# Small-head attention: the order of statistics and P transposes, and the order of stores and small transfers at the start

## The chip, the cores and the metric

The kernel runs on one NeuronCore of one Trainium2 chip. The metric is the device time of one execution in microseconds. Five engines work side by side, each through its own queue in program order: TensorE (PE; its weight loads are shown as PEld), VectorE (DVE), ScalarE (ACT), GpSimd (POOL) and SyncE (SP), which here only issues transfers. They wait for each other by semaphores.

## The reference, cut to what matters

A tower of four layers over x [64, 64, 128], each a gated cross-attention to a context [64, 64, 128] and a gated feed-forward part:

```python
x = x + tanh(g_xattn[0]) * L0_xattn(layernorm(x), ctx)   # one head of 128, causal
x = x + tanh(g_ffn[0])   * L0_ffn(layernorm(x))          # quantised, depthwise convolution over 3 tokens
x = x + tanh(g_xattn[1]) * L1_xattn(layernorm(x), ctx)   # 16 heads of 64
x = x + tanh(g_ffn[1])   * L1_ffn(layernorm(x))          # 8 experts, the best one
x = x + tanh(g_xattn[2]) * L2_xattn(layernorm(x), ctx)   # 16 heads of 8, biases
x = x + tanh(g_ffn[2])   * L2_ffn(layernorm(x))
x = x + tanh(g_xattn[3]) * L3_xattn(layernorm(x), ctx)   # 16 heads of 8, rotary
x = x + tanh(g_ffn[3])   * L3_ffn(layernorm(x))

# L2_xattn; L3_xattn is the same with rotated q and k and without biases
q, k, v = split_heads(x @ Wq.T + bq), split_heads(ctx @ Wk.T + bk), split_heads(ctx @ Wv.T + bv)
p = softmax(q @ k.T / sqrt(8))
out = merge_heads(p @ v) @ Wo.T + bo
```

## The kernel before

**Tiles and steps.** The 4096 tokens are 32 tiles of 128 (two sequences of 64 each). x stays on the chip as `residual`. Every layer is a software pipeline over the tiles: a layer has functions `tensor`, `scalar`, `vector` and `gpsimd`, each called once for every step g with the layer's own step s = g - start. In step s a stage with lag n works on tile s - n (`live(s, n)` says whether there is one). The order of instructions in an engine's queue is the order of these calls, written out by hand. The layers follow each other with starts of `front` (which runs the first attention a0, the first feed-forward part f0 and the second attention a1 together, steps 0 to 38 and on), then f1, a2, f2, a3, f3.

**Small heads.** a2 and a3 are both built by `small_head_attention` (L1521), with 16 heads of 8. A tile passes through: layer-norm statistics (VectorE: `bn_first` L151, `bn_second` L156, `bn_third` L163), power and normalisation (GpSimd: L170, L190), transposition of x (TensorE L198) into bank 0 (`psX`) and its copy (ScalarE L1697), the product with Wq (L1581, in a3 also L1583), its copy with scale (L1688) or, in a3, a copy (L1684) and two GpSimd operations that rotate it (L1545, L1549), the masked copies of the keys `Kd` (GpSimd L1557), the scores (TensorE L1596), maxima (VectorE L1719, two halves), differences (L1728, two halves), exponentials (ScalarE L1713, two halves), transposes of the probabilities P (TensorE L1609, two halves of four, both into bank 7, `psT`), each half copied to `PT` by ScalarE (L1673), values (TensorE L1624, the second eight products behind the second copy), reciprocal of the sums (VectorE L1749), the product `on` (L1759), its transposition (TensorE L1631) into the other half of bank 0, its copy `oT` (ScalarE L1705, L1703), the product with Wo (TensorE L1637) and the addition to the residual (VectorE L204). `transpose_p` of the second half waits until the first half has been copied out of bank 7.

**The waits around the moved lines.** The reciprocal waits for `pv_done`, the last product of values. `bn_second` has a wait of its own for `xh_done` of two tiles earlier. `x_bank_free` lets TensorE wait until ScalarE has emptied bank 0. `x_transpose` waits for `xh_done`, which GpSimd's L190 counts. On VectorE the small-head layer's step s deals with values of tile s - 6, which TensorE makes in its own step s + 1.

**The first stage.** The keys and values of a2 and a3 need only the context. `Ahead` makes them in the first stage, in chunks of four tiles (eight chunks, made in steps 2 to 9), into one of two sets of buffers in `T` and `E`. A step later GpSimd finishes the last part (L536) and SP stores the chunk, four transfers of 256 KB (`Ahead.store`, L547), after waiting for the store of the chunk before, for ScalarE's copies and for GpSimd's part:

```python
        if c >= 1:
            sp.wait_ge(self.stored, 64 * c)
        sp.wait_ge(self.copied, 3 * c + 3)
        sp.wait_ge(self.added, c + 1)
```

ScalarE's first copy of chunk c (L511) waits until chunk c - 2 has left the buffers; the first copies of a1 into `T` (L927) wait for the chunk before the last, a1's first maxima (VectorE L957) for the last. The small transfers of `Ffn0.load_beside` (L710, L711; four per step, 63 values each) bring each token's quantisation step to its neighbours; they wait for `round1`, which VectorE counts with L823 in the middle of a step, and VectorE's first operation of the next step (`tap`, L787) needs them. SP runs all this in one queue; in steps 5 to 10 there are both small transfers and a store.

Of the kernel before, what the change touches and what calls it, by code (L numbers as in the profile page):

```python
# [43 lines left out]
def live(s, lag):  # L44

    return 0 <= s - lag < NT
# [1474 lines left out]
def small_head_attention(core, k, H, name, w, rotary, gate, i, before, next_late):  # L1521
# [3 lines left out]
    S = Stream(core, name, i)  # L1525
    B = S.base
# [116 lines left out]
    def tensor(pe, s):  # L1643
        if s == 0:
            pe.wait_ge(core.filled, FILLED)
        if live(s, 7):
            transpose_p(pe, s - 7, (s - 7) % 2, 0)
        if live(s, 9):
            out_project(pe, s - 9, (s - 9) % 2)
        if live(s, 4):  # L1650
            project_q(pe, s - 4, s % 2)
        x_bank_free(pe, s)
        if live(s, 3):
            S.x_transpose(pe, s - 3, k["ident"])
        if live(s, 8):
            out_transpose(pe, s - 8, s % 2)
        if live(s, 7):
            transpose_p(pe, s - 7, (s - 7) % 2, 1)
            values(pe, s - 7, (s - 7) % 2)
        if live(s, 5):  # L1660
            scores(pe, s - 5, (s - 5) % 2)

    def scalar(act, s):
# [14 lines left out]
        if live(s, 4):  # L1678
            t, p = s - 4, s % 2
            act.wait_ge(q_done, t + 1)  # L1680
            if rotary:
                if t >= 2:
                    act.wait_ge(q_ready, t - 1)
                nc.scalar.copy(qs[p].rearrange("p n s -> p (n s)"), psQK[:, 0:2 * P]).then_inc(q_copied, 1)  # L1684
            else:
                if t >= 2:
                    act.wait_ge(s_done, 2 * t - 2)
                nc.scalar.activation(Q[p][:, :], psQK[:, 0:P], ACT.Identity, bias=k[w + "bq"][:, :],  # L1688
                                     scale=8.0 ** -0.5).then_inc(q_ready, 1)
        if live(s, 8):  # L1690
            act.wait_ge(otr_done, s - 7)
        if live(s, 3):
            t, p = s - 3, (s - 3) % 2
# [4 lines left out]
        if live(s, 8):  # L1698
# [5 lines left out]
            else:  # L1704
                nc.scalar.activation(oT[p][:, :], psX[:, P:2 * P], ACT.Identity, bias=k[w + "bv"][:, :])\  # L1705
                    .then_inc(oT_done, 1)
        if live(s, 7):
            copy_p(s - 7, (s - 7) % 2, 1)
        if live(s, 6):
            t, p = s - 6, s % 2  # L1710
            for hf in range(2):
# [21 lines left out]
    def vector(dve, s):  # L1733
# [7 lines left out]
            subtract(dve, s - 5, (s - 5) % 2, 1)  # L1741
        if live(s, 1):
            S.bn_first(dve, s - 1)
        if live(s, 6):
            t, p = s - 6, s % 2
            dve.wait_ge(pv_done, t + 1)
            if t >= 2:
                dve.wait_ge(on_done, t - 1)
            nc.vector.reciprocal(rinv[p][:, :].unsqueeze(2), o9[:, :, 8:9]).then_inc(rinv_done, 1)  # L1749
        if live(s, 1):  # L1750
            if B + s >= 3:
                dve.wait_ge(S.n.xh_done, B + s - 2)
            S.bn_second(dve, s - 1)
        if live(s, 6):
            t, p = s - 6, s % 2
            dve.wait_ge(rinv_done, t + 1)
            if t >= 2:
                dve.wait_ge(otr_done, t - 1)
            nc.vector.tensor_tensor(on[p][:, :].rearrange("p (h e) -> p h e", e=8), o9[:, :, 0:8],  # L1759
                                    rinv[p][:, :].unsqueeze(2).broadcast_to([P, NH, 8]), ALU.mult)\  # L1760
                .then_inc(on_done, 1)
        if live(s, 1):
            S.bn_third(dve, s - 1)

    layer = Layer(LAG, tensor, scalar, vector, gpsimd)
    layer.freed = {2: (sub_done, 2 * NT), 3: (sub_done, 2 * NT), 4: (q_copied if rotary else q_ready, NT), 5: (sub_done, 2 * NT), 6: (sub_done, 2 * NT),
# [305 lines left out]
def build(nc, w, out):  # L2072
    with ExitStack() as c:
# [26 lines left out]
        def _(sp):  # L2100
# [13 lines left out]
            load(2)  # L2114
            more = {2: (3, 4), 4: (5,), 6: (6,), 7: (7,)}
            for g in range(2, NT + 5):
                if g >= 5:
                    first.load_beside(sp, g - 5)
                if ahead.chunk(g, 1) is not None:
                    ahead.store(sp, ahead.chunk(g, 1))  # L2120
                for i in more.get(g, ()):
                    load(i)
                if g == 5:
# [174 lines left out]
```

## Time and profile before

| | |
|---|---|
| median of 3 runs | 1166.01 us (1165.83 to 1169.9) |
| the profiled execution | 1162.76 us |
| its span in the trace | 1161.0 us |
| mean granted TensorE clock | 0.987 of full speed |
| busy, share of the span | PE 90%, PEld 67%, DVE 73%, ACT 59%, POOL 47% |
| transfers | 31.89 MB, mean 27 GB/s; 219 and 207 GB/s in the first two fortieths |

The span is the time from the first to the last instruction of the profiled execution; a busy share is the time in which an engine had an instruction under way. TensorE's share is modelled, since its products overlap. All times below are microseconds from the start of the span. In rows of instructions the columns are start, duration, engine, line, operation, output<-inputs with partitions x elements, and how many instructions the row merges; in square brackets is the engine's idle time before it and what ended it.

### The profile page before, as it was taken

To read this page: it belongs to the slowest core of one execution; us is meant where nothing else is said; L and a number is where in the kernel's file an instruction comes from. 1 tells how busy PE (TensorE), PEld (TensorE's weight loads), DVE (VectorE), ACT (ScalarE), POOL (GpSimd) and SP (SyncE) were. 2 spreads that over 40 slices of the span, in tenths; PEclk is the share of its full clock that TensorE was granted. 3 is DMA by queue.
4 is the path that set the end of the run, shared out by engine and by line. 5 is a ranking of instruction groups with operands and counts; after the bars stand their busy time and mean duration, and the time that the engine had idled before them with its cause. 6 is when DMAs were issued, how large, how long until landed. Compare 5 with 4: busy or idle time off the path is not lost.

```text
span 1161.0 us, 31175 instructions
## 1 busy us (share of the span) xinstructions
PE 1049.7 (90%) x10548; PEld 776.6 (67%) x10580; DVE 844.9 (73%) x2787; ACT 688.5 (59%) x1704; POOL 551.1 (47%) x683
## 2 busy tenths in 40 slices
PE   5787999999999999999899978888898888889999
PEld 3455666666666666666577756666786666668887
DVE  2675888888888888854788877777687777765553
ACT  3364777777777777765344456666555666654433
POOL 2554555555555555521444455544237777721110
PEclk9998999999999999999999999999898999999999
DMA  6622200000000000000010001101000101000000
GB/s 219 207 92 73 77 1 2 2 1 2 1 2 1 2 2 2 1 1 1 14 24 1 2 3 38 35 23 38 20 2 2 38 21 38 21 2 17 21 21 25
DMA packets 44652, 31.89 MB, mean 27 GB/s; under 512 B 28241, under 2 KB 36690, under 8 KB 44114
## 3 DMA queue, kind: packets, MB, share of 16 engines
q1 hardware_dynamic: 44498, 29.90, 8.8%
q8 instruction: 88, 1.44, 0.6%
q14 instruction: 66, 0.54, 0.2%
HBM read 19.24 MB, written 10.49 MB: 26 GB/s over the span
## 4 chain that ended last, share of the span: by engine, by line
PE 42%; POOL 23%; issue 19%; DVE 8%; ACT 3%; DMA 2%; SPq 2%; POOLq 0%; DVEq 0%; ACTq 0%
PE banks L882 10%; POOL Kd L1557 5%; POOL rstd L170 5%; POOL E L986 5%; PE banks L894 5%; POOL hidd L796 4%; PE banks L1976 3%; PE banks L1954 3%; POOL xh L190 2%; PE banks L1339 2%; PE banks L1314 2%; PE banks L1318 2%; PE banks L874 2%; POOL pack_l_att L1545 2%; DVE a_ssum L976 2%
## 5 line engine op out<-in xcount | busy, mean ns | idle before, releaser
L170 POOL TENSOR_TENSOR rstd<-var,minus_half 128x1 f32<-128x1 f32 x192 | 107.0, 557 | 273.7 <-DVE var L163 273.6
L874 PE MATMUL banks<-context,AT 128*128 128x128 f32 x1024 | 131.9, 278 | 3.8 <-ACT T L927 2.9
L874 PEld LDWEIGHTS banks<-context,AT 128*128 128x128 f32 x1024 | 124.1, 194 | 4.7 <-ACT T L927 3.0
L986 POOL TENSOR_TENSOR E<-E,a_rinv 128x512 f32<-128x512 f32 x64 | 66.5, 1060 | 123.4 <-DVE a_rinv L981 123.4
L882 PE MATMUL banks<-B,context 128*64 128x512 f32 x512 | 120.2, 605 | 0.2 <-ACT pack_l_att L936 0.2
L1673 ACT COPY PT<-banks 128x512 f32<-128x512 f32 x128 | 74.9, 585 | 65.3 <-PE banks L1609 65.1
L936 ACT COPY pack_l_att<-banks 128x512 f32<-128x512 f32 x128 | 75.1, 586 | 47.1 <-PE banks L882 47.1
L927 ACT COPY T<-banks 128x512 f32<-128x512 f32 x128 | 74.8, 587 | 41.9 <-PE banks L874 36.5
L796 POOL TENSOR_TENSOR hidd<-hidd,f_u 128x512 f32<-128x512 f32 x64 | 81.7, 1277 | 34.9 <-DVE f_u L787 30.2
L198 PE MATMUL banks<-pack_first,xh 128*128 128x128 f32 x192 | 55.7, 290 | 45.7 <-POOL xh L190 35.4
L1624 PE MATMUL banks<-pack_l_att,PT 128*64 128x18 f32 x2048 | 83.3, 215 | 6.2 <-issue 0.2
L1624 PEld LDWEIGHTS banks<-pack_l_att,PT 128*64 128x64 f32 x2048 | 70.8, 138 | 23.5 <-ACT PT L1673 12.3
L1719 DVE TENSOR_REDUCE rmax<-banks 128x8 f32<-128x512 f32 x128 | 82.4, 685 | 4.8 <-PE banks L1596 4.3
L1609 PE MATMUL banks<-pack_first,E 128*128 128x128 f32 x512 | 81.9, 283 | 2.2 <-ACT PT L1673 2.0
L1728 DVE TENSOR_TENSOR E<-banks,rmax 128x512 f32<-128x512 f32 x128 | 81.7, 679 | 0.0
L957 DVE TENSOR_REDUCE a_rmax<-banks 128x8 f32<-128x512 f32 x64 | 44.1, 691 | 50.7 <-PE banks L894 45.5
L1609 PEld LDWEIGHTS banks<-pack_first,E 128*128 128x128 f32 x512 | 57.2, 142 | 28.3 <-ACT E L1713 23.1
L1713 ACT ACTIVATE E<-E 128x512 f32<-128x512 f32 x128 | 73.9, 627 | 0.4 <-DVE E L1728 0.3
L882 PEld LDWEIGHTS banks<-B,context 128*64 128x64 f32 x512 | 29.1, 135 | 66.5 <-ACT pack_l_att L936 44.8
L1557 POOL TENSOR_TENSOR Kd<-T,pack_others 128x512 f32<-128x512 f32 x64 | 66.5, 1040 | 8.2 <-DVE rmax L1719 8.2
L913 PEld LDWEIGHTS banks<-pack_l_att,PT 128*64 128x64 f32 x1024 | 58.0, 137 | 17.9 <-issue 17.9
L1749 DVE RECIPROCAL rinv<-banks 128x16 f32<-128x16 f32 x64 | 16.5, 257 | 68.7 <-PE banks L1624 68.6
(235 smaller groups left out, 2789.2 us busy)
## 6 DMA issues: line engine op xcount, KB each, us to landing
T<-kept_keys SPq DMA_DIRECT2D x16, 256.0 KB, 2.8
pack_l_att<-kept_values SPq DMA_DIRECT2D x64, 64.0 KB, 2.7
pack_others<-in_others SPq DMA_DIRECT2D x1, 2142.5 KB, 8.5
residual<-in_x SPq DMA_DIRECT2D x8, 256.0 KB, 4.9
context<-in_ctxT SPq DMA_DIRECT2D x8, 256.0 KB, 5.9
kept_keys<-T SPq DMA_DIRECT2D x8, 256.0 KB, 2.4
kept_values<-T SPq DMA_DIRECT2D x8, 256.0 KB, 2.6
kept_keys<-E SPq DMA_DIRECT2D x8, 256.0 KB, 2.4
```

The costliest lines, as they stand in the source:

```text
L170: self.nc.gpsimd.tensor_tensor(n.rstd[t % 2][:, :], n.var[t % 2][:, :], minus_half[:, :], ALU.pow).then_inc(n.rstd_done, 1)
L796: self.nc.gpsimd.tensor_tensor(h, h, other, ALU.add).then_inc(self.add_done, 1)
L874: last = self.nc.tensor.matmul(self.psM[j % 2][:, h * P:(h + 1) * P], self.k["AT"][:, 4 * j + h, :], self.core.ctx(t), start=True, stop=True)
L882: last = self.nc.tensor.matmul(self.psM[m % 2][64 * j:64 * j + 64, :], self.core.ctx(t)[:, 64 * b:64 * b + 64], self.k["B"][:, j, q4:q4 + ...
L936: self.nc.scalar.copy(self.U[t % 2][:, b, q4:q4 + 4, :].rearrange("p a b -> p (a b)"), self.psM[m % 2][:, :])\
L986: self.nc.gpsimd.tensor_tensor(ev, ev, self.rinv[t % 2][:, 8 * hf:8 * hf + 8].unsqueeze(2).broadcast_to([P, 8, SEQ]), ALU.mult).then_inc(s ...
L1557: nc.gpsimd.tensor_tensor(Kd[p][:, :, :, :], kt.rearrange("p (b k) -> p b k", b=NB).unsqueeze(2).broadcast_to([P, NB, 4, SEQ]), k["jmask"] ...
L1609: last = nc.tensor.transpose(psT[:, m * P:(m + 1) * P], E[p][:, hf, m * P:(m + 1) * P], k["ident"][:, :])
L1624: last = nc.tensor.matmul(o9[64 * b:64 * b + 64, 2 * m:2 * m + 2, :], PT[p][:, m, 64 * b:64 * b + 64], V[t // XCHUNK % 2][:, t % XCHUNK, b ...
L1673: nc.scalar.copy(PT[p][:, 4 * hf:4 * hf + 4, :].rearrange("p a b -> p (a b)"), psT[:, :])\
L1719: nc.vector.tensor_reduce(rmax[p][:, 8 * hf:8 * hf + 8].rearrange("p (g j) -> p g j", g=2), psS[hf].rearrange("p g (j k) -> p g j k", k=SE ...
L1728: nc.vector.tensor_tensor(E[p][:, hf, :].rearrange("p (g j k) -> p g j k", g=2, k=SEQ), psS[hf].rearrange("p g (j k) -> p g j k", k=SEQ), ...
```

## The change

Three things change order; no operation is added or taken away. In `small_head_attention`, VectorE's `bn_second` and `bn_third` move up to `bn_first`, ahead of the reciprocal and the product `on`; TensorE's transposes of the second half of P move ahead of `x_bank_free`, the transposition of x and `out_transpose`, and ScalarE's copy of them ahead of the copies of x and oT. In `build`, SP's store of a chunk moves ahead of `load_beside` in each step.

```diff
@@ tensor
         if live(s, 4):
             project_q(pe, s - 4, s % 2)
+        if live(s, 7):
+            transpose_p(pe, s - 7, (s - 7) % 2, 1)
         x_bank_free(pe, s)
         if live(s, 3):
             S.x_transpose(pe, s - 3, k["ident"])
         if live(s, 8):
             out_transpose(pe, s - 8, s % 2)
         if live(s, 7):
-            transpose_p(pe, s - 7, (s - 7) % 2, 1)
             values(pe, s - 7, (s - 7) % 2)
@@ scalar
+        if live(s, 7):
+            copy_p(s - 7, (s - 7) % 2, 1)
         if live(s, 8):
             act.wait_ge(otr_done, s - 7)
...
-        if live(s, 7):
-            copy_p(s - 7, (s - 7) % 2, 1)
         if live(s, 6):
             t, p = s - 6, s % 2
@@ vector
         if live(s, 1):
             S.bn_first(dve, s - 1)
+            if B + s >= 3:
+                dve.wait_ge(S.n.xh_done, B + s - 2)
+            S.bn_second(dve, s - 1)
+            S.bn_third(dve, s - 1)
         if live(s, 6):
             t, p = s - 6, s % 2
             dve.wait_ge(pv_done, t + 1)
             if t >= 2:
                 dve.wait_ge(on_done, t - 1)
             nc.vector.reciprocal(rinv[p][:, :].unsqueeze(2), o9[:, :, 8:9]).then_inc(rinv_done, 1)
-        if live(s, 1):
-            if B + s >= 3:
-                dve.wait_ge(S.n.xh_done, B + s - 2)
-            S.bn_second(dve, s - 1)
...
-        if live(s, 1):
-            S.bn_third(dve, s - 1)
@@ build, block.sync
             for g in range(2, NT + 5):
+                if ahead.chunk(g, 1) is not None:
+                    ahead.store(sp, ahead.chunk(g, 1))
                 if g >= 5:
                     first.load_beside(sp, g - 5)
-                if ahead.chunk(g, 1) is not None:
-                    ahead.store(sp, ahead.chunk(g, 1))
```

## Rows read from the trace of the kernel before

**Rows 1.** Windows, reciprocals L1749 alone: stretch, length, busy (xcount), granted clock, DMA

```profile
681.20:807.60 126.40, 6.95 (x27) 1.00 0.11 27
891.10:1016.60 125.50, 6.94 (x27) 1.00 0.11 27
807.60:819.50 11.90, 0.77 (x3) 1.00 0.19 45
819.50:825.20 5.70, 0.26 (x1) 0.66 0.01 3
```

**Rows 2.** Windows, busy (xcount) of PE, PEld, DVE, ACT, POOL, clock, DMA; a2 and a3

```profile
700.00:800.00 100.00, 81.97 (x1348) 63.48 (x1332) 76.76 (x216) 62.51 (x150) 50.48 (x65) 1.00 0.12 28
900.00:1000.00 100.00, 85.03 (x1380) 66.64 (x1376) 77.15 (x217) 64.50 (x150) 74.77 (x108) 1.00 0.12 30
```

**Rows 3.** Timeline of one step of a2, 750 to 755

```profile
750.59 0.55 PEld L1624 LDWEIGHTS banks<-pack_l_att,PT 128*64 128x64 f32 x16 [0.20 <-ACT PT L1673]
...
751.17 0.69 PE L1596 MATMUL banks<-Kd,Q 32*64 32x256 f32 x16
751.29 0.26 DVE L1749 RECIPROCAL rinv<-banks 128x16 f32<-128x16 f32 x1 [1.07 <-PE banks L1624]
751.46 0.12 DVE L156 BATCH_NORM_AGGREGATE mv<-bn 128x2 f32<-128x6 f32 x1
...
751.79 0.14 DVE L163 TENSOR_SCALAR var<-mv 128x1 f32<-128x1 f32 x1
751.79 0.66 PE L1609 MATMUL banks<-pack_first,E 128*128 128x128 f32 x4
751.93 1.29 DVE L1719 TENSOR_REDUCE rmax<-banks 128x8 f32<-128x512 f32 x2
752.01 0.56 POOL L170 TENSOR_TENSOR rstd<-var,minus_half 128x1 f32<-128x1 f32 x1 [2.19 <-DVE var L163]
...
752.53 0.58 ACT L1673 COPY PT<-banks 128x512 f32<-128x512 f32 x1 [0.95 <-PE banks L1609]
...
752.67 0.80 POOL L190 TENSOR_SCALAR xh<-residual,mv,rstd 128x128 f32<-128x128 f32 x1
...
753.73 0.30 PE L198 MATMUL banks<-pack_first,xh 128*128 128x128 f32 x1 [0.73 <-POOL xh L190]
...
753.97 0.60 PE L1609 MATMUL banks<-pack_first,E 128*128 128x128 f32 x4
...
754.59 0.28 DVE L151 BATCH_NORM_STATS2 bn<-residual 128x6 f32<-128x128 f32 x1
754.61 0.58 ACT L1673 COPY PT<-banks 128x512 f32<-128x512 f32 x1
```

**Rows 4.** Timeline of one step of a3, GpSimd's rotation and keys

```profile
958.32 0.73 POOL L1545 TENSOR_TENSOR pack_l_att<-pack_l_att,pack_others 128x256 f32<-128x256 f32 x1
...
959.54 1.04 POOL L1557 TENSOR_TENSOR Kd<-T,pack_others 128x512 f32<-128x512 f32 x1
```

**Rows 5.** Waits, 40 to 126: engine line <- awaited: total, times, longest

```profile
ACT E L511 <- DMA kept_keys<-E: 7.2, 2, 4.0
...
DVE a_rmax L957 <- DMA kept_keys<-E: 5.2, 1, 5.2
...
ACT T L927 <- DMA kept_keys<-T: 4.3, 1, 4.3
...
DVE residual L204 <- PE banks L613: 2.5, 2, 1.7
```

**Rows 6.** Timeline of a first-stage step with both kinds of transfers, 36 to 47

```profile
36.43 1.27 POOL L536 TENSOR_TENSOR T<-PT 128x512 f32<-128x512 f32 x1
...
38.32 0.90 SPq L710 DMA_DIRECT2D f_beside<-f_steps  x1
...
43.00 0.46 SPq L547 DMA_DIRECT2D kept_keys<-T  x1
...
46.12 0.69 ACT L511 ACTIVATE T<-banks,pack_ahead 128x512 f32<-128x512 f32 x1 [3.06 <-DMA kept_keys<-T]
```

**Rows 7.** Windows, all engines, the stretch behind the last store

```profile
107.90:114.80 6.90, 5.54 (x25) 5.42 (x27) 5.29 (x11) 3.56 (x11) 4.98 (x4) 0.51 0.00 0
```

More of the change, by code:

```diff
@@ L1749, in vector @@
             nc.vector.reciprocal(rinv[p][:, :].unsqueeze(2), o9[:, :, 8:9]).then_inc(rinv_done, 1)
-        if live(s, 1):
-            if B + s >= 3:
-                dve.wait_ge(S.n.xh_done, B + s - 2)
-            S.bn_second(dve, s - 1)
-        if live(s, 6):
-            t, p = s - 6, s % 2
             dve.wait_ge(rinv_done, t + 1)
```

## The prediction

> **What bounds the kernel now.** The table of the profile is read first, then the engines by stage, then one step of the stage that the change touches, then the waits of the first stage. No engine is full: in the steady part of either small-head layer VectorE is busy 77% and ScalarE 63 to 65% of the time, and TensorE's modelled 82 to 85% is not all work that must follow itself [rows 2]. The granted clock there is 1.00. So a step is set by a chain through the engines, and the reader has to find the one that closes on itself.
>
> The step length comes from the starts of the reciprocal L1749, one for each tile: 27 of them in 126.4 us in the first layer (a2) and 27 in 125.5 us in the second (a3), 4.65 us each, but at the end of a2, when no tile is left that needs statistics, 3 in 11.9 us, 3.97 each [rows 1]. A step without statistics is thus 0.68 us shorter, though all products, transposes and exponentials of its tile are still there.
>
> One step of a2 shows why [rows 3]. From start to start: second transposes of P (753.97) to their copy (754.61) 0.64; the copy to the weights of the second half of values (750.59, one step later 755.24) 0.63; these to the reciprocal (751.29) 0.70; the reciprocal to the third statistics operation L163 (751.79) 0.50; to GpSimd's power (752.01) 0.22; to GpSimd's normalisation L190 (752.67) 0.66; to the transposition of x (753.73) 1.06; to the second transposes of P (753.97) 0.24. The sum is 4.65: exactly the step. Two links exist only because of the order in a queue: L156 and L163 stand behind the reciprocal, which waits 1.07 us for values, and the second transposes of P stand behind the transposition of x, which needs GpSimd.
>
> **Part 1: the statistics.** The three operations move directly behind the two differences. Nothing is added; the `xh_done` wait in front of L156 moves with it, and now reciprocal, product `on` and the next step's maxima stand behind it, but it asks for the normalisation of two tiles earlier, which has left GpSimd a whole step before, so I cost it at 0. L163 then ends some 0.7 us after L151 starts (its three durations 0.28, 0.12 and 0.14 and twice the 0.08 that GpSimd's start takes behind L163's end, 751.93 to 752.01 [rows 3], an estimate), near 755.3 instead of 756.4. Power and normalisation follow 1.1 us earlier, while TensorE has passed another first transposes, copy and second transposes. This cuts the loop at its 0.50 and makes 0.22 + 0.66 + 1.06 parallel.
>
> **Part 2: second transposes and their copy.** Both go ahead of the transposition of x, of `out_transpose` and of ScalarE's copies of x and oT. No instruction more. The copy can no longer be late through x. What is late next is the single bank 7: first transposes to copy 0.74 (751.79 to 752.53), copy 0.58 and 0.05 to release, second transposes to copy again 0.74 (the row of the second has 0.64), 0.63, second half of values to scores 0.58 (750.59 to 751.17), scores to the next first transposes 0.62: 3.94 us, or 3.84 with 0.64 [rows 3]. The steps without statistics measure the same loop at 3.97 [rows 1], and I take that. What else has to fit: VectorE, maxima to statistics 2.66 (751.93 to 754.59), statistics 0.7, reciprocal and product 0.5, makes 3.86; ScalarE is busy 0.63 x 4.65 = 2.9 and GpSimd 2.4. ScalarE's exponentials now come behind the copy of the second half; by the same rows (0.74 + 0.63 + 0.74, then the two small copies, and an exponential of some 0.6) the next first transposes could start after about 3.7. All are below 3.97, VectorE by 0.1 only.
>
> a2 saves 27 x (4.655 - 3.97) = 18.5 us.
>
> In a3 GpSimd also turns the queries: 1.22 us from the first turn (958.32) to the copy for the keys (959.54), then 1.04 [rows 4], and 0.66 + 0.80 for power and normalisation [rows 3], with hand-overs 3.85 in each step. Its chain passes through VectorE too: statistics 0.7, GpSimd 3.85, release to TensorE 0.26 (1.06 less the 0.80 of L190), scores to maxima 0.75 (751.17 to 751.93), 2.66 to the next statistics. That is 8.2, spread over two steps: 4.1, of which I strike 0.05 for operations that start before their forerunner ends (L1749 to L156 is 0.17 for a duration of 0.26). So 4.05 in a3: 125.5 - 27 x 4.05 = 16.1 us.
>
> **Part 3: chunk stores ahead of the small transfers.** In six steps of the first stage (`front`) SP issues four stores of a chunk (1 MB) behind `load_beside`, which waits for `round1` in mid-step and takes four issues. The chunk has long been ready: in the first such step at 37.7 (36.43 + 1.27), the small transfers begin at 38.32, the last store is issued at 43.00, the first three issues of 0.46 earlier at 41.6, and their landing lets ScalarE go on at 46.12 after 3.06 idle [rows 6]. The same wait stands 2 x 3.6 us at L511 for the E buffers and once more in nearly that size for the T buffers; the last two chunks hold ScalarE's copies of T for 4.3 us (L927) and VectorE's maxima for 5.2 (L957) [rows 5]. What of it is on the path: of the first two ScalarE waits, VectorE's own idle time before the residuals, 2.5 us (L613) [rows 5], all of it; of the other two 0.5, since there TensorE also multiplies weights ahead of what ScalarE reads (bounds 0 and 2.5); of the 4.3 about 1.9, the rest hides behind VectorE's own work on the tile (bounds 0 and 4.3); of the 5.2, 4.1, since the scores that the maxima read come about a microsecond into it (bounds 0 and 5.2). That is 9.0. Against it: in the first of the six steps the stores are ready only 0.6 us before `round1`, so their issue (1.9 us, four at 0.46) delays the small transfers by 1.3, and in the second step the 2 MB load of the next layer's weights is ahead of the stores: 0.3. Behind the 5.2 us stall, in which TensorE has nothing to do either, the granted clock is 0.51 for 6.9 us, the lower of its two levels, with TensorE busy 5.54 [rows 7]. With the stall gone the fall should be too: at 2.4 instead of 1.2 GHz half of that work time, 2.8, is saved; I take 2.0 as lying on the path (bounds 0 and 2.8). Together 9.0 - 1.6 + 2.0 = 9.4. Bounds of this part: a loss of 27 if the small transfers are late in every step (second rival), a gain of 14 if every VectorE idle time named counts in full (2.5 + 2.5 + 4.3 + 5.2, less what is against it, and the clock's share lost).
>
> **Sum.** 18.5 + 16.1 + 9.4 = 44.0. The profiled execution took 1162.8 (span 1161.0), which would become 1118.8. The median of the runs is 1166.0, 3.3 above it; carried over, 1122.
>
> **Rivals.**
> *Another loop is close behind* (chance 0.14). VectorE has 0.1 us of room and GpSimd in a3 less. If own-result waits and release times that the old order hid bring a step to 4.3, only 54 x 0.35 = 19 is saved there: 1166 - 19 - 9 = 1138. For it: the 3.97 was read where VectorE has no statistics and GpSimd almost nothing to do. Against it: the terms are start-to-start rows of full steps.
> *The small transfers are late* (0.10). They are needed by the first operation of VectorE's next step, and SP runs in order. If in all six steps they go behind stores still under way, each costs from the 1.9 of issue up to the 4.5 from the first store's issue to its landing (41.6 to 46.1): 11 to 27 us instead of the 9 gained, 1142 to 1158. For it: the first step, where data are ready only just ahead. Against it: in the later five the store's data come with the end of VectorE's previous step, some 6 us ahead of `round1`. The Trainium skill ("DMA: Bandwidth & Descriptors", Queues, rings and completion order) says that on each DMA engine descriptors are consumed in ring order; by that rule the small ones do stand behind whatever part of the stores is left.
> *Occupancy decides* (0.05). The order is changed but no engine gets less to do. If the step were held by TensorE's 82% [rows 2], whose idle fifth is only the hand-over between dependent groups, a2 and a3 keep 4.65 and only part 3 pays: 1157. The Trainium skill ("Perfetto Trace Analysis", Identifying the Most-Contended Engine) would have the engine with the highest occupancy improved first, and this change relieves none; by that rule the heads would stay as they are. Against it stands the step at 3.97.
> *Slower* (0.03). TensorE's clock falls in a small-head layer. In the step at 819.5 with a granted clock of 0.66 the reciprocals are 5.7 us apart instead of 3.97 [rows 1]. If the new rhythm let the clock fall and stay low, each step would cost 1.05 more than now; the 44 us are used up after 44 / 1.73 = 25 of the 54 steps, and all 54 at the low level give 1166 + 57 - 9 = 1214. Against it: TensorE idles less than now, and the current steps hold 1.00 with more idle time.
>
> **How the numbers follow.** The forecast has 0.68: 1122, by its own terms 1112 (front +14, the run as quick as the profiled one) to 1130. The range 1110 to 1142 takes in the first rival and the near end of the second. A measurement here tells about 0.5% (6 us) from no change. Every case but the last is faster by over 0.5% at its price; 0.03 of the second and third together falls within it where the costs of both meet, and 0.01 beyond: faster 0.93, same 0.03, slower 0.04.
>
> **What would show it.** In the profile after: reciprocals L1749 about 3.97 apart in a2 and 4.05 in a3; the wait of GpSimd's power for L163 no longer followed by a late transposition of x; ScalarE's P copies waiting for the transposes only. In the first stage no wait for `kept_keys` at L511, L927 or L957, no fall of the clock behind it, and the small transfers late by at most 1.3 us in the step with the first moved store. It is wrong if a step stays above 4.2, if VectorE is idle before `f_beside` more than before, or if the clock falls within a layer.

## The result, and the profile after

The changed kernel takes 1121.95 us (median of 4 runs, 1120.98 to 1123.18), the kernel before 1167.68 (4 runs, 1165.83 to 1169.9). The ratio is 0.9608, with a 95% interval of 0.9583 to 0.9633. The profiled execution took 1123.18 with a span of 1121.4, against 1162.76 and 1161.0 before: 39.6 us less.

Below, windows from start to start of the small-head reciprocals place the difference (L1754 now, L1749 before):

- up to the first reciprocal of a2: 681.2 before, 676.5 now, 4.7 us won
- 27 steps of a2: 126.4 before, 107.3 now, 19.1 won
- end of a2 and the stages between the two small-head layers: 83.5 before, 82.0 now, 1.5 won
- 27 steps of a3: 125.5 before, 108.7 now, 16.8 won
- from there to the end: 144.4 before, 146.9 now, 2.5 lost
- together 4.7 + 19.1 + 1.5 + 16.8 - 2.5 = 39.6, the difference of the spans

The windows with the reciprocals alone, as in [rows 1]: stretch, length, VectorE busy (count), granted clock, DMA share, GB/s.

```profile
676.50:783.80 107.30, 6.96 (x27) 1.00 0.13 32
865.80:974.50 108.70, 6.97 (x27) 1.00 0.12 32
```

A step is now 107.3 / 27 = 3.97 us in a2 and 108.7 / 27 = 4.03 in a3. Before it was 4.68 and 4.65. The same engines in all, to be set against [rows 2]:

```profile
700.00:780.00 80.00, 74.80 (x1280) 59.63 (x1284) 74.94 (x202) 59.12 (x143) 47.26 (x60) 1.00 0.14 35
880.00:960.00 80.00, 77.10 (x1280) 62.03 (x1280) 74.87 (x200) 57.95 (x140) 69.69 (x101) 1.00 0.13 34
```

VectorE is now busy 94% of the time and was 77%. It does the same work in fewer microseconds. One step of a2 in the timeline, to be read beside [rows 3]:

```profile
724.11 0.69 PE L1596 MATMUL banks<-Kd,Q 32*64 32x256 f32 x16
724.15 0.15 DVE L163 TENSOR_SCALAR var<-mv 128x1 f32<-128x1 f32 x1
724.23 0.26 DVE L1754 RECIPROCAL rinv<-banks 128x16 f32<-128x16 f32 x1
724.39 0.56 POOL L170 TENSOR_TENSOR rstd<-var,minus_half 128x1 f32<-128x1 f32 x1 [1.51 <-DVE var L163]
...
724.73 0.66 PE L1609 MATMUL banks<-pack_first,E 128*128 128x128 f32 x4
724.87 1.29 DVE L1720 TENSOR_REDUCE rmax<-banks 128x8 f32<-128x512 f32 x2
...
725.47 0.59 ACT L1674 COPY PT<-banks 128x512 f32<-128x512 f32 x1 [0.53 <-PE banks L1609]
...
726.21 0.63 PE L1609 MATMUL banks<-pack_first,E 128*128 128x128 f32 x4 [0.27 <-ACT PT L1674]
...
726.56 0.14 PEld L198 LDWEIGHTS banks<-pack_first,xh 128*128 128x128 f32 x1
...
726.87 0.59 ACT L1674 COPY PT<-banks 128x512 f32<-128x512 f32 x1 [0.53 <-PE banks L1609]
...
726.98 1.17 PE L1624 MATMUL banks<-pack_l_att,PT 128*64 128x18 f32 x32
...
727.53 0.28 DVE L151 BATCH_NORM_STATS2 bn<-residual 128x6 f32<-128x128 f32 x1
727.77 1.16 ACT L1714 ACTIVATE E<-E 128x512 f32<-128x512 f32 x2
727.92 0.18 DVE L156 BATCH_NORM_AGGREGATE mv<-bn 128x2 f32<-128x6 f32 x1
...
728.13 0.15 DVE L163 TENSOR_SCALAR var<-mv 128x1 f32<-128x1 f32 x1
728.21 0.26 DVE L1754 RECIPROCAL rinv<-banks 128x16 f32<-128x16 f32 x1
...
728.70 0.31 PEld L1609 LDWEIGHTS banks<-pack_first,E 128*128 128x128 f32 x3 [0.39 <-ACT E L1714]
```

The reader should see two things. L163 now starts 0.08 ahead of the reciprocal (724.15 and 724.23), where it started 0.50 behind it, and GpSimd's power starts at 724.39. The transposition of x (L198) comes at 726.56 with no idle time before it. The old loop of 4.65 is open. What closes now is bank 7: scores 724.11, first transposes 724.73, their copy 725.47, second transposes 726.21, their copy 726.87, values 726.98 and scores again 3.97 after the last. ScalarE waits 0.53 before each copy, and TensorE waits for the copy before the second transposes. The profile also puts a wait of 0.39 before the first transposes down to ScalarE's exponentials (L1714). The first of the two ends near 728.4, 0.3 ahead of the transposes at 728.70, while a copy of P that ends at 726.06 lets TensorE go on within 0.15 (726.21). So by these rows the exponentials have a little room, and the scores ahead of the transposes, in TensorE's own order, are what holds them.

In the first stage the small transfers (L710) and the 2 MB load (L2121) now look like this (timeline of the transfer queue; its durations are those of the issue):

```profile
39.13 0.33 SPq L547 DMA_DIRECT2D kept_keys<-T  x1
...
41.01 0.90 SPq L710 DMA_DIRECT2D f_beside<-f_steps  x1
...
44.20 0.47 SPq L2121 DMA_DIRECT2D pack_l_att<-in_l_att  x1
44.79 0.35 SPq L547 DMA_DIRECT2D kept_keys<-E  x1
...
50.86 0.75 SPq L710 DMA_DIRECT2D f_beside<-f_steps  x1
```

The waits of VectorE's first operation of a step for the small transfers, behind the first and the second step that have both kinds of transfers (timeline of VectorE; the profile names the issue for the first, but e5 and e7 below show that its length follows the order of the transfers):

```profile
45.30 0.75 DVE L787 SCALAR_TENSOR_TENSOR hidd<-banks,f_beside,pack_l_ffn 128x512 f32<-128x512 f32 x1 [2.40 <-issue]
...
57.94 0.75 DVE L787 SCALAR_TENSOR_TENSOR hidd<-banks,f_beside,pack_l_ffn 128x512 f32<-128x512 f32 x1 [3.84 <-DMA f_beside<-f_steps]
```

In the kernel before they were 1.08 and 0.91. The issues of 44.7 to 47.5 by size and median time from issue to landing:

```profile
kept_keys<-E SPq DMA_DIRECT2D x2, 256.0 KB, 9.8
kept_values<-E SPq DMA_DIRECT2D x2, 256.0 KB, 9.3
```

None of the three waits of [rows 5] on a landing store is left between 40 and 126, apart from 2.6 us at ScalarE's L511 in the step of that slow store. The stretch of [rows 7] runs at the full clock; a low one is now at 58.8, behind the 3.84 us stall, and near the end there is one of 10.2 us. The columns are those of [rows 2]:

```profile
107.90:114.80 6.90, 6.23 (x47) 3.94 (x45) 5.66 (x18) 4.70 (x12) 4.55 (x4) 1.00 0.00 0
58.80:62.30 3.50, 3.50 (x16) 3.20 (x17) 2.46 (x7) 1.02 (x3) 2.67 (x2) 0.51 0.54 205
990.70:1000.90 10.20, 9.87 (x69) 7.70 (x69) 4.24 (x19) 4.56 (x15) 1.64 (x3) 0.50 0.01 3
```

### The profile page after: what moved, and what is told of

Its sections match the earlier page's. It is cut to its first block, busy times and chain, and to the rows that moved or that the text cites. A ratio compares the mean times of both kernels' runs of the same rounds, so it can differ in the third digit from the quotient of the medians.

```text
span 1121.4 us, 31207 instructions
## 1 busy us (share of the span) xinstructions
PE 1046.7 (93%) x10580; PEld 776.6 (69%) x10580; DVE 855.8 (76%) x2787; ACT 685.9 (61%) x1704; POOL 550.9 (49%) x683
## 4 chain that ended last, share of the span: by engine, by line
PE 53%; POOL 18%; issue 14%; DVE 8%; ACT 5%; DMA 1%; SPq 1%; POOLq 0%; ACTq 0%; DVEq 0%
PE banks L882 10%; POOL E L986 5%; PE banks L894 5%; POOL hidd L796 4%; PE banks L1609 4%; POOL rstd L170 3%; PE banks L1624 3%; PE banks L1973 3%; POOL Kd L1557 3%; PE banks L1951 3%; PE banks L1339 2%; PE banks L1596 2%; DVE f_u L787 2%; PE banks L1314 2%; PE banks L1318 2%
## 5 line engine op out<-in xcount | busy, mean ns | idle before, releaser
L882 PE MATMUL banks<-B,context 128*64 128x512 f32 x512 | 120.2, 605 | 0.2 <-ACT pack_l_att L936 0.2
L936 ACT COPY pack_l_att<-banks 128x512 f32<-128x512 f32 x128 | 75.0, 586 | 47.5 <-PE banks L882 47.5
L1609 PE MATMUL banks<-pack_first,E 128*128 128x128 f32 x512 | 83.1, 285 | 16.1 <-ACT PT L1674 16.1
L1609 PEld LDWEIGHTS banks<-pack_first,E 128*128 128x128 f32 x512 | 54.3, 142 | 50.9 <-issue 29.2
L1729 DVE TENSOR_TENSOR E<-banks,rmax 128x512 f32<-128x512 f32 x128 | 81.9, 681 | 0.0
L1624 PE MATMUL banks<-pack_l_att,PT 128*64 128x18 f32 x2048 | 76.1, 214 | 0.0
L1714 ACT ACTIVATE E<-E 128x512 f32<-128x512 f32 x128 | 74.6, 641 | 0.4 <-DVE E L1729 0.2
L204 DVE SCALAR_TENSOR_TENSOR residual<-banks,tanh_gates,residual 128x128 f32<-128x128 f32 x128 | 42.8, 335 | 26.2 <-PE banks L1980 14.3
L913 PE MATMUL banks<-pack_l_att,PT 128*64 128x128 f32 x1024 | 61.4, 273 | 0.0
```

The lines of the kernel that those rows point to most:

```text
L882: last = self.nc.tensor.matmul(self.psM[m % 2][64 * j:64 * j + 64, :], self.core.ctx(t)[:, 64 * b:64 * b + 64], self.k["B"][:, j, q4:q4 + ...
L913: last = self.nc.tensor.matmul(self.psOut[64 * b:64 * b + 64, :], self.PT[t % 2][:, m, 64 * b:64 * b + 64], self.U[t % 2][:, b, m, :], sta ...
L936: self.nc.scalar.copy(self.U[t % 2][:, b, q4:q4 + 4, :].rearrange("p a b -> p (a b)"), self.psM[m % 2][:, :])\
L1609: last = nc.tensor.transpose(psT[:, m * P:(m + 1) * P], E[p][:, hf, m * P:(m + 1) * P], k["ident"][:, :])
L1624: last = nc.tensor.matmul(o9[64 * b:64 * b + 64, 2 * m:2 * m + 2, :], PT[p][:, m, 64 * b:64 * b + 64], V[t // XCHUNK % 2][:, t % XCHUNK, b ...
L1729: nc.vector.tensor_tensor(E[p][:, hf, :].rearrange("p (g j k) -> p g j k", g=2, k=SEQ), psS[hf].rearrange("p g (j k) -> p g j k", k=SEQ), ...
```

## The experiments

Theory: two loops were opened in the heads, bank 7 now sets a2 and a loop over two steps through GpSimd sets a3, and the stores' new place pays in the first stage less what it delays. The rivals: VectorE, at 94%, is the bound; bank 7 alone sets both layers; the first stage's losses come from something else than the order in the transfer queue. Every kernel was measured beside the kernel before.

### The parts alone

**e1**: the heads' edits with the order of SP as before. **e2**: the SP order alone.

```
 e1:             if g >= 5:
                     first.load_beside(sp, g - 5)
                 if ahead.chunk(g, 1) is not None:
                     ahead.store(sp, ahead.chunk(g, 1))
```

> The two edits in the small heads, with SP's order as before. Theory (the parts add up): the steps of a2 and a3 are those of the changed kernel (3.98 and 4.02 us), the first stage is that of the kernel before, so steady steps of the first stage begin near 126.4 us instead of 121.8, and the time is 4 to 5 us above the changed kernel's, ratio to before 0.965. Rival (the front's new order costs as much as it gives, and what looks like its gain is the start of the execution): equal to the changed kernel within 1.5 us.

> SP's new order alone, small heads as before. Theory: the first stage as in the changed kernel, steps of a2 and a3 at 4.65; 4 to 6 us faster than before, ratio 0.996, with the step behind the 2 MB weight load stretched by 3 to 4 us by small transfers that land late. Rival: no gain, ratio 1.000.

**e3**: the statistics ahead of the reciprocal, transposes and copy as before. **e4**: second transposes and copy moved, statistics as before.

```
 e3: +            S.bn_second(dve, s - 1)        # ahead of the reciprocal
     +            S.bn_third(dve, s - 1)
 e4: +        if live(s, 7):
     +            transpose_p(pe, s - 7, (s - 7) % 2, 1)   # ahead of x_bank_free
```

> Only the statistics moved up. Theory A (either edit alone opens the loop of 4.65 us, which passes through both): the transposition of x no longer comes late, so the second transposes behind it do not wait either, and a2 and a3 step at 3.98 to 4.05; ratio 0.965 to 0.968. Theory B (both edits are needed): the second P copy still stands behind the copies of x and oT, and the step is 4.2 to 4.4, ratio 0.975 to 0.985.

> Only the second transposes of P and their copy moved ahead, statistics still behind the reciprocal. Theory A (either edit alone opens the loop): x comes late but only values stand behind it; values, reciprocal, third statistics operation, power, normalisation, transposition, first half of values sum to 3.9 us, so bank 7's 3.98 holds in a2; in a3 GpSimd's longer chain starts 0.5 us or more later, 8.8 us over two steps, so 4.4 there; ratio 0.970. Theory B (both edits are needed): above 4.3 in both.

Measured (three rounds each): e1 1128.51 us, 0.967 (0.9646 to 0.9694); e2 1159.27, 0.9937 (0.9912 to 0.9962); e3 1131.31, 0.9703 (0.9678 to 0.9727); e4 1140.08, 0.9773 (0.9752 to 0.9794). The kernel before stood at 1167.46 here, so the heads give 39.0 and the stores 8.2: 47.2 in all, against 45.7 for the whole change. The parts add up within their intervals. The stores were expected to give 4 to 6 and gave more.

The heads' edits do not add up among themselves: 36.1 (e3) and 27.4 (e4) against 39.0 for both. Either one opens the loop, as the first theory had it, but e3 lacks 2.8 us of both. Their steps, windows of the reciprocals, first e3 in a2 and in a3:

```profile
695.00:776.30 81.30, 5.16 (x20) 1.00 0.14 35
898.30:954.90 56.60, 3.61 (x14) 1.00 0.12 31
```

then e4 in a2 and in a3:

```profile
694.70:786.90 92.20, 5.93 (x23) 1.00 0.15 37
878.80:956.50 77.70, 4.64 (x18) 1.00 0.12 30
```

With the statistics alone the step is 4.07 and 4.04, a little above the 3.98 to 4.05 expected. With the transposes alone it is 4.01 in a2, but 4.32 in a3 (expected: 3.98 and 4.4; the ratio of 0.970 that went with them was too low), where reciprocals come 4.0 and 4.6 apart in turn: a loop over two steps of 8.63, which passes through the 0.5 us that the statistics wait behind the reciprocal.

### The order in the transfer queue

**e5**: the 2 MB load goes one step earlier, ahead of the first moved store.

```
-                if g == 5:
+                if g == 4:
                     sp.dma_start(k["l1_att"][:, :], w["l1_att"])
```

> The changed kernel with one line moved: the 2 MB load of the next layer's weights is issued one step earlier (g == 4 instead of g == 5), ahead of the first moved store and not between it and the second. Theory A (the second store of the front, 44.8 to 57.1 us, and the small transfers behind it land late because the queue works in order and the 2 MB are ahead of them): tap 0 to tap 0 in that step falls from 12.6 to about 10 us, the second store lands within 4 us of its last issue, and the time falls by 2 to 4 us, ratio to the kernel before 0.958 against 0.9608. Theory B (the delay comes from the store standing ahead of the small transfers alone): the step stays at 12 to 12.7 and the ratio at 0.960 to 0.962.

**e7**: the same, and in the step g == 5 alone the store stays behind the small transfers.

```
-                if ahead.chunk(g, 1) is not None:
+                if g != 5 and ahead.chunk(g, 1) is not None:
                     ahead.store(sp, ahead.chunk(g, 1))
                 if g >= 5:
                     first.load_beside(sp, g - 5)
+                if g == 5:
+                    ahead.store(sp, ahead.chunk(g, 1))
```

> As the run before last (weights one step earlier), and in the first step with a store (g == 5) the small transfers stay ahead of the store as in the kernel before. Theory A (in that step the store delays the small transfers by 1.3 us, since its data come only just ahead): tap 0 of the next step 1 to 2 us earlier than with the store first, and the time 1 us lower again, ratio 0.957. Theory B (the later store then delays the following step by as much): no difference to that run within 0.2%.

Measured (five rounds): e5 1121.29 us, 0.9612 (0.9585 to 0.9639); e7 1119.22, 0.9588 (0.9565 to 0.9612). The time alone decides nothing, since the intervals overlap that of the changed kernel. The 2 to 4 us expected of e5 did not come. The traces decide. The same two waits of VectorE as above, in e5:

```profile
45.14 0.75 DVE L787 SCALAR_TENSOR_TENSOR hidd<-banks,f_beside,pack_l_ffn 128x512 f32<-128x512 f32 x1 [3.75 <-issue]
...
55.72 0.75 DVE L787 SCALAR_TENSOR_TENSOR hidd<-banks,f_beside,pack_l_ffn 128x512 f32<-128x512 f32 x1 [0.90 <-DMA f_beside<-f_steps]
```

The second wait is 0.90 and not 3.84, and the second store of e5, issued between 44 and 47, lands normally:

```profile
DMA to landing us min/median/max: 2.0/2.5/2.7
```

From L787 to L787 the second step takes 10.58 in e5. In the seven traces with the new order and the load in its old place (the changed kernel, e2, e6 and e8 to e11) it takes 12.02 to 12.73, mean 12.3, in the four with the old order 10.7 to 10.8, in e7 10.40. So behind the load the new order costs 1.6 to 1.9 us there.

But e5 pays in the first step for what it wins in the second: the wait there is 3.75 and not 2.40, since the first store and the small transfers are now behind the load. In e7, with the load as early but the small transfers ahead of the store, that wait is as short as before:

```profile
43.88 0.75 DVE L787 SCALAR_TENSOR_TENSOR hidd<-banks,f_beside,pack_l_ffn 128x512 f32<-128x512 f32 x1 [1.06 <-PE banks L721]
```

So the store ahead of the small transfers costs 2.40 - 1.06 = 1.3 in the first step (L823, which releases the small transfers, to L787: 5.8 in the seven traces, 4.5 in e7 and the four with the old order), and in e5 the load costs another 1.35 there.

The first operation of the eighth step, from which all kernels run alike (14.57 a step), starts at 119.2 in e5 and 117.8 in e7, at 120.2 to 121.8, mean 120.9, in the seven traces, and at 126.4, 127.9, 128.2 and 128.3, mean 127.7, in the four with the old order. These starts also hold what differs ahead of the first step with both kinds: its L823 starts between 38.0 and 39.5. Counted from it, the four take 88.3 to 89.9 us, mean 89.2, the seven 81.3 to 82.4, mean 81.9, e5 81.2 and e7 78.4. So the new order gives 7.3 net, the load one step earlier only 0.7 more, and e7 3.5 more, of which 1.3 is the first step and 1.9 the second. That e5's time shows no gain fits: it has nearly none to show. e7 is the fastest kernel of the study, but it isn't shown faster than the changed kernel.

### What sets the step now

**e8**: one more statistics operation of VectorE per small-head step, behind L151, into a tile that nobody reads.

```
             S.bn_first(dve, s - 1)
+            nc.vector.bn_stats(H.spare[rotary][:, 6 * (s - 1):6 * s], S.core.x(s - 1))
...
             S.bn_second(dve, s - 1)
```

> The changed kernel with one more statistics operation of VectorE, 0.28 us, in each of the 64 small-head steps, written to a tile that nobody reads, so the outputs are the same. Theory A (VectorE needs 3.86 of the 3.98 us): the first 0.12 us are free, a2 steps of about 4.14, a3, whose two-step loop passes through this place on VectorE once in two steps, 4.02 + 0.14 = 4.16 at least and 4.3 at most; ratio 0.969. Theory B (VectorE has room of 0.3 or more as its wait for the scores suggests): a2 stays at 3.98. Theory C (VectorE is full now): a2 4.26, ratio 0.975.

Measured (three rounds): 1123.72 us, 0.9623 (0.9599 to 0.9648), steps of 3.97 and 4.01. None of the theories was tested, since the probe cost nothing where it stood: from L151 to L156 VectorE needs 0.39 without it (727.53 to 727.92 above) and 0.39 with it. By these rows it waits there for L151's result. It does not wait for `xh_done`, for that wait stands ahead of the added operation, which starts 0.20 behind L151, as soon as an independent operation can by e9's rows. So the operation was moved.

**e9**: the same operation ahead of L151.

```
+            nc.vector.bn_stats(H.spare[rotary][:, 6 * (s - 1):6 * s], S.core.x(s - 1))
             S.bn_first(dve, s - 1)
```

> The changed kernel with one more statistics operation of VectorE (0.28 us, written to a tile that nobody reads, outputs the same) in each small-head step, this time directly behind the differences and ahead of the first statistics operation. In the run with the same operation behind it the operation cost nothing, since VectorE was waiting there for its own result (0.39 from the first to the second statistics operation with it and without it). Here it lengthens VectorE's row by 0.20 (start to start). Theory A (VectorE's row in a step takes 3.92 of 3.98, and in a3 a loop over two steps through statistics and GpSimd, 8.03, sets the step): a2 4.10 to 4.18, a3 4.10 to 4.18, ratio 0.967 to 0.970. Theory B (VectorE has room, bank 7 alone sets the step): a2 and a3 unchanged, ratio 0.961.

**e10**: one small operation of GpSimd behind the normalisation, also into the spare tile.

```
             S.pool_norm(pool, s - 1)
+            nc.gpsimd.tensor_tensor(H.spare[rotary][:, 6 * (s - 1):6 * (s - 1) + 1],
+                                    k["minus_half"][:, :], k["minus_half"][:, :], ALU.mult)
```

> The changed kernel with one small operation of GpSimd (128 x 1, some 0.1 to 0.5 us, outputs the same) behind the normalisation in each small-head step. Theory A (in a3 the loop over two steps, statistics, GpSimd's row to the keys, scores, maxima, differences, statistics, sets the step; in a2 GpSimd has over 1.5 us idle in a step): a2 stays at 3.98, a3 rises by half of the operation's time, 4.07 to 4.27, or by all of it once GpSimd's own 3.65 of 4.02 is full. Theory B (bank 7 sets a3 too): a3 stays within 0.02 of 4.02 until GpSimd is full.

**e11**: each copy of P as two copies of 256 columns.

```
-            nc.scalar.copy(PT[p][:, 4 * hf:4 * hf + 4, :]..., psT[:, :]).then_inc(pt_copied, 1)
+            nc.scalar.copy(half[:, 0:2 * P], psT[:, 0:2 * P])
+            nc.scalar.copy(half[:, 2 * P:4 * P], psT[:, 2 * P:4 * P]).then_inc(pt_copied, 1)
```

> The changed kernel with each of ScalarE's two copies of P out of bank 7 (128 x 512, 0.58 us) made as two copies of 256 columns, one behind the other; outputs the same. By the row of 128 x 128, 0.27 us, and that of 512, 0.58, the pair takes some 0.1 us longer to its end. Theory A (the loop through bank 7, first transposes, copy, second transposes, copy, second half of values, scores, is what sets the a2 step): a2 rises by the full two extensions, 3.98 to about 4.18, and a3 to 4.15 or above; ratio 0.970. Theory B (VectorE's row, 3.92 of 3.98, or something else sets it): a2 rises by less than 0.1.

Measured (three rounds): e9 1128.75 us, 0.9677 (0.9647 to 0.9708); e10 1126.99, 0.9653 (0.9626 to 0.968); e11 1129.65, 0.9678 (0.9652 to 0.9704). The windows of the reciprocals, a2 and a3 of each, first e9:

```profile
708.00:768.40 60.40, 3.86 (x15) 1.00 0.12 29
884.40:925.60 41.20, 2.58 (x10) 1.00 0.12 28
```

e10:

```profile
686.10:785.50 99.40, 6.45 (x25) 1.00 0.14 34
886.00:951.60 65.60, 4.13 (x16) 1.00 0.14 34
```

e11:

```profile
685.00:783.20 98.20, 6.14 (x24) 1.00 0.14 35
888.30:974.40 86.10, 5.41 (x21) 1.00 0.14 33
```

The steps by these rows:

| kernel | a2 | a3 | of a3, in turn |
|---|---|---|---|
| changed kernel | 3.97 | 4.03 | 4.00, 4.04 |
| e9, VectorE 0.20 longer | 4.03 | 4.12 | 4.03, 4.21 |
| e10, GpSimd 0.19 longer | 3.98 | 4.10 | 3.99, 4.21 |
| e11, each copy 0.06 to 0.07 longer | 4.09 | 4.10 | 4.10, 4.10 |

e11 settles a2: from the first copy to the second transposes it is now 0.80 (723.07 to 723.87) instead of 0.74, from the second copy to the scores 1.28 (720.43 to 721.71) instead of 1.21, and the step is 0.12 longer. The whole extension arrives, so a loop through both copies sets it. Another way through both copies, by the exponentials to the first transposes, would be stretched as much by e11; only the room in the rows speaks against it (0.29 from the end of the first exponential to the transposes, in e11 too), and no run tried it. e9 gives VectorE's own need: 0.20 longer, it sets a step of 4.03, so its row takes 3.82 and has 0.15 to spare, at 94% busy. The spare time is where VectorE waits for the scores: from `on` to the maxima 0.35 in the changed kernel (724.52 to 724.87) and 0.21 in e9. e10 does nothing in a2, where GpSimd is idle 1.51 in a step, and in a3 lengthens two steps by 0.17 together, 8.03 to 8.20: the loop over two steps. e9 lengthens it too, by 0.21. In e11 it vanishes, since two steps of bank 7, 8.20, are now longer than 8.03. The expected extension of 0.1 a copy was too much, so that both layers of e11 came below the 4.15 and 4.18 expected, and e9's a2 was expected at 4.10 or more; the rest came as theory A had it.

How the loop of a3 passes is to be read in the changed kernel, timeline of 924 to 926: the keys end at 925.90, and only then do the scores start.

```profile
924.84 1.08 PEld L1624 LDWEIGHTS banks<-pack_l_att,PT 128*64 128x64 f32 x32 [0.17 <-issue]
...
924.86 1.04 POOL L1557 TENSOR_TENSOR Kd<-T,pack_others 128x512 f32<-128x512 f32 x1
...
926.00 0.67 PE L1596 MATMUL banks<-Kd,Q 32*64 32x256 f32 x13
...
926.22 0.56 POOL L170 TENSOR_TENSOR rstd<-var,minus_half 128x1 f32<-128x1 f32 x1 [0.31 <-DVE var L163]
```

### Scores ahead of the second transposes

**e6**: an attempt to take the scores out of the loop through bank 7.

```
             project_q(pe, s - 4, s % 2)
+        if live(s, 5):
+            scores(pe, s - 5, (s - 5) % 2)
         if live(s, 7):
             transpose_p(pe, s - 7, (s - 7) % 2, 1)
 ...
             values(pe, s - 7, (s - 7) % 2)
-        if live(s, 5):
-            scores(pe, s - 5, (s - 5) % 2)
```

> The changed kernel with scores of the small heads issued between the query projection and the second transposes of P, no longer behind values. Theory A (the loop through bank 7 and TensorE's order, first transposes, copy, second transposes, copy, values, scores, holds the a2 step at 3.98): scores leave that loop, which becomes about 3.4; VectorE's own work of 3.86 is next, so a2 steps of 3.85 to 3.9 (3 us less over 27), a3 at 3.95 to 4.05, ratio 0.957 to 0.959. Theory B (VectorE's 94% is already the bound, the rest being its own starts): a2 stays at 3.98, ratio 0.9605. Theory C (scores now wait for GpSimd's keys, and all transposes and values wait behind them): a3 above 4.1, ratio above 0.963.

Measured (five rounds): 1356.52 us, 1.1621 (1.1594 to 1.1648), 16% slower than the kernel before. None of the three theories came near. One step of it, timeline:

```profile
737.78 1.16 PE L1596 MATMUL banks<-Kd,Q 32*64 32x256 f32 x16 [1.29 <-DVE E L1729]
...
738.88 1.11 PE L1609 MATMUL banks<-pack_first,E 128*128 128x128 f32 x4
...
740.03 0.59 ACT L1674 COPY PT<-banks 128x512 f32<-128x512 f32 x1 [3.12 <-PE banks L1609]
...
740.35 1.90 PE L1624 MATMUL banks<-pack_l_att,PT 128*64 128x18 f32 x32
...
742.30 0.26 DVE L1754 RECIPROCAL rinv<-banks 128x16 f32<-128x16 f32 x1 [3.98 <-PE banks L1624]
```

and the windows of all engines, columns as in [rows 2]:

```profile
672.00:676.00 4.00, 2.21 (x39) 1.36 (x39) 3.72 (x12) 2.17 (x5) 2.37 (x3) 1.00 0.00 0
676.00:925.30 249.30, 208.09 (x1983) 161.49 (x1969) 115.31 (x316) 94.47 (x221) 69.20 (x87) 0.50 0.07 18
925.40:976.60 51.20, 47.90 (x364) 41.28 (x363) 42.63 (x216) 28.00 (x124) 23.34 (x39) 1.00 0.01 2
976.60:1232.60 256.00, 219.79 (x2050) 172.38 (x2051) 120.06 (x320) 95.33 (x227) 108.25 (x153) 0.50 0.05 14
```

The scores write the banks which the differences (L1729) read, and each half has a single place. Issued ahead of the second transposes they must wait for this step's differences. The second transposes, values and reciprocal wait behind them, and the next maxima behind the reciprocal. What had run side by side on TensorE and VectorE now follows one behind the other: scores 737.78, transposes 738.88, copy 740.03, values 740.35, reciprocal 742.30, then maxima and differences, and the next scores 7.89 later. In addition the granted clock fell to 0.50, the lower of its two levels, at the start of either layer and stayed there to its end. In the rows above the four stretches from the scores to the reciprocal, in which TensorE works, take 1.10, 1.15, 0.32 and 1.95, together 4.52. In the changed kernel the same stretches take 0.62, 0.66, 0.11 and 1.23 (724.11 to 724.73, then 726.21 to 726.87, 726.98 and 728.21), 2.62. By these rows the clock has 1.9 of the 3.9 us that a step lost, and the order 2.0. That is an estimate from two kernels; a run of this order at the full clock was not made.

## Why the prediction was right, and where its steps missed

The forecast was 1122 with a range of 1110 to 1142, and 1121.95 was measured. The mechanism in the heads was right; that the number fits to a tenth is luck. The profiled executions differ by 39.6 us, where the sum had 44.0, and the medians by 45.7: runs differ by a few microseconds, and the median before had been taken as 1166.0, where four runs give 1167.68. Step by step:

- **The loop of 4.65.** Right. Both cuts were shown alone (e3, e4). That either one already gives most of the gain was not said, and the sum did not need it.
- **a2 at 3.97 by bank 7.** Right in value and cause: 3.97 measured, 19.1 saved for 18.5 forecast, and e11 shows the loop, with the rows for the exponentials. The 0.6 between them is the forecast's 4.655 for a row whose 126.4 / 27 is 4.68: three of its 27 steps take 4.9. VectorE's row was put at 3.86, it is 3.82 (e9).
- **a3 at 4.05 by the loop over two steps.** Right in cause (e9, e10 and the turns of 4.00 and 4.04), 4.03 measured, 16.8 saved for 16.1.
- **`xh_done` ahead of L156 costs nothing.** Right, by the added operation of e8 that starts behind this wait without delay.
- **The stalls on stores.** They are gone but for 2.6 us at L511. Gross, from L823 to the eighth step, the first stage won 89.2 - 78.4 = 10.8 (e7 against the old order), where the forecast had 9.0 + 2.0. But its parts were mis-sized and made up for each other: the first four waits lie in the steps two to five, which together became 1.0 shorter (46.3 to 45.3 in e7, where the first of these waits is still 2.7 us, and to 45.5 in e5, where none is left in them) for 3.0 forecast, and the last two and the clock behind them in the two steps that follow, 9.9 (38.5 to 28.6) for 1.9 + 4.1 + 2.0 = 8.0.
- **The small transfers in the first step.** 1.3 forecast, 1.3 measured.
- **The second step, behind the 2 MB load.** This term was mis-sized most: 0.3 forecast, 1.6 to 1.9 measured. The stores do reach the queue before the small transfers, but behind 2 MB; they land 8.9 to 10.7 us after their issue, and VectorE then waits 3.84 for the small ones. The first and the second effect together make the rival "small transfers late" true in two steps of six, at some 3 us and not the 11 to 27 of all six. One of the forecast's own signs of being wrong came with it: VectorE is idle before `f_beside` more than before. For this rival the forecast drew on the Trainium skill ("DMA: Bandwidth & Descriptors", Queues, rings and completion order), by which each DMA engine takes its descriptors in ring order. The trace agrees: what was issued behind the load landed after 8.9 to 10.7 us.
- **The sum of part 3.** 9.4 forecast. 4.7 between the two profiled executions, 7.3 between the means of the traces counted from L823, 8.2 by the times of e2. The smallest comes from a profile of before whose first stage was the quickest of four.
- **The clock.** The fall of [rows 7] is gone as forecast. A shorter one of 3.4 us came behind the new stall at 57.9, at 57 to 59 in four more of the seven traces, near 46 in the other two and in e5, and not at all in e7, which has neither long wait. The 10.2 us of low clock behind a3, 3.4 before, were in no term, and the record gives their price: from the 28th reciprocal of a3 to the end e2 and e9, which have them too, take 146.7 and 146.9, and the seven other kernels with 3.4 take 144.4 to 145.6, among them e1 and e5, whose code there is the changed kernel's. So by these rows the 2.5 us lost there go with the clock, which falls longer in some executions, and not with the new order. In the same way the 1.5 us won between the small-head layers go with a low stretch of 3.4 at the end of a2 in place of 10.2 before, which is back in e5 and e7, and with it 84.1 us from layer to layer.
- **Its bounds.** The lower end "by its own terms", 1112, does not come out: 1118.8 less the 4.6 that lie between 9.4 and 14 is 1114. Nor does the 14: 2.5 + 2.5 + 4.3 + 5.2 less 1.6 is 12.9. Neither was used in the 1122.
- **Rivals.** The other loop close behind was there in a3 and costs 0.06 a step. Occupancy did not decide: TensorE and VectorE had been at 82 and 77% and went to 94%. The slower case did not come with this change, but e6 shows that it was no idle thought.

Of the difference of 4.4 in the profiled execution, 4.7 are the first stage and 2.5 the clock behind a3, less 1.3 that the steps gave more and 1.5 from the stages between the layers.

## What to carry to other kernels

Write down the loop that closes on itself, link by link, until its sum is the step; a cut at one of its queue orders then pays up to the next loop, which a stretch without the cut work may already show. Moving an operation forward in a queue is safe only if what it waits for is ready there: the same kind of move, applied to the scores, made the kernel 16% slower, about half of it by a clock that fell. When something is moved past another transfer, look also at what large load lies ahead of it in the same queue; moving the load ahead by one step only moved most of the wait by one step (e5).

## What was not expected of the hardware

- An operation of 0.28 us placed between two dependent operations of VectorE cost nothing (e8): 0.39 from the start of the first to that of the second, with and without it. One place earlier it costs 0.20.
- The granted clock stayed at its lower level for 249 us with TensorE busy 208 of them by the profile (e6), while in the kernel before 82 of 100 went with the full clock [rows 2]. At the lower level TensorE's operations take longer (scores to transposes 1.10 against 0.62), so its share there is stretched, and the busy share of the profile doesn't tell which level a stretch will have. In e6 the fall followed 4 us in which TensorE was busy 2.21.
- Four stores of 256 KB each took 8.9 to 10.7 us to land behind a load of 2 MB, and 2.0 to 2.7 with the load issued earlier (e5).
